# ScalarE copies the turned probabilities of 24 heads and makes W1's high part; the loop is written out

**Profiler page.** How to read it: one execution, slowest core, us unless ns; L and a number is a source line. 1 busy time by engine, 2 the same in 40 slices (tenths; PEclk the granted TensorE clock), 3 DMA queues, 4 the chain that set the end, 5 groups by cost and what they waited for, 6 DMA issues and landing times.

```text
span 1036.8 us, 24585 instructions
## 1 busy us (share of the span) xinstructions
PE 964.7 (93%) x6556; PEld 824.1 (79%) x6556; DVE 772.7 (75%) x2331; ACT 744.8 (72%) x1790; POOL 641.4 (62%) x630
## 2 busy tenths in 40 slices
PE   4888999999999999999999999999999999999954
PEld 3866898788888888788888878888888878888742
DVE  5786677887878787887878797887878788785332
ACT  2265868697886969698886969698796969795521
POOL 2666747866667586666757676666757676651232
PEclk9699999999999999999999999999999999999975
DMA  7689646647455455646455554645545554631100
GB/s 224 163 233 295 197 127 156 193 137 188 159 142 180 139 170 148 189 135 184 156 142 167 161 176 128 208 132 162 175 134 168 164 177 131 204 91 57 47 13 10
DMA packets 162426, 159.62 MB, mean 154 GB/s; under 512 B 22284, under 2 KB 155316, under 8 KB 162388
## 3 DMA queue, kind: packets, MB, share of 16 engines
q1 hardware_dynamic: 156468, 152.87, 50.7%
q10 hardware_dynamic: 5920, 6.29, 2.0%
HBM read 121.27 MB, written 4.24 MB: 121 GB/s over the span
## 4 chain that ended last, share of the span: by engine, by line
issue 31%; POOL 27%; PE 16%; SPq 6%; DMA 5%; DVE 1%; POOLq 1%; ACT 1%; DVEq 0%; ACTq 0%
POOL bias L1365 20%; SPq L493 6%; PE mid_ps L772 4%; DMA bias<-in_fside 4%; PE mid_ps L633 2%; PE end_ps L633 2%; PE mid_ps L640 2%; POOL k_lo L1373 1%; POOL x1T_lo L1378 1%; PE pt_ps L628 1%; PE ctx_ps L717 1%; POOL resid L1386 1%; POOL rsp L1369 1%; POOLq L278 1%; POOL x L1420 1%
## 5 line engine op out<-in xcount | busy, mean ns | idle before, releaser
L1365 POOL TENSOR_TENSOR bias<-bias,mask_add 128x512 f32<-128x512 f32 x256 | 332.0, 1318 | 27.1 <-DMA bias<-in_fside 24.9
L976 ACT ACTIVATE probs<-bias,nmax 128x256 f32<-128x256 f32 x512 | 255.0, 500 | 75.1 <-DVE nmax L1186 74.0
L1186 DVE CUSTOM_DVE_ANT_0 bias<-sc_ps,bias 128x256 f32<-128x256 f32 x512 | 191.3, 417 | 50.0 <-PE sc_ps L699 41.9
L1192 DVE COPY probsT<-pt_ps 128x512 f32<-128x512 f32 x256 | 175.5, 686 | 49.4 <-PE pt_ps L628 48.4
L628 PE MATMUL pt_ps<-ident,probs 128*128 128x128 f32 x1024 | 158.6, 278 | 13.3 <-ACT probs L976 7.0
L628 PEld LDWEIGHTS pt_ps<-ident,probs 128*128 128x128 f32 x1024 | 122.5, 143 | 38.9 <-issue 15.9
L918 ACT ACT_TABLE_LOAD x95 | 121.9, 1283 | 9.6 <-DVE u L1310 6.0
L699 PE MATMUL sc_ps<-k_pad,q_stack 128*128 128x256 f32 x512 | 119.0, 329 | 3.0 <-DVE nmax L1186 2.2
L772 PE MATMUL mid_ps<-woe,hT 128*128 128x256 f32 x512 | 120.8, 379 | 0.9 <-ACT hT L918 0.9
L633 PE MATMUL mid_ps<-x3T,wi 128*128 128x256 f32 x512 | 120.8, 380 | 0.4 <-ACT hT L918 0.4
L772 PE MATMUL mid_ps<-w,hT 128*128 128x256 f32 x512 | 119.7, 381 | 0.5 <-ACT hT L918 0.5
(11 more groups left out here) (183 smaller groups left out, 1906.7 us busy)
## 6 DMA issues: line engine op xcount, KB each, us to landing
bias<-in_fside SPq DMA_DIRECT2D x128, 512.0 KB, 4.0
wi<-in_Wi SPq DMA_DIRECT2D x16, 1024.0 KB, 7.4
woe<-in_Woe SPq DMA_DIRECT2D x16, 1024.0 KB, 5.5
q_stack<-q_hi SPq DMA_DIRECT2D x64, 128.0 KB, 3.2
q_stack<-q_lo SPq DMA_DIRECT2D x64, 128.0 KB, 3.5
k_pad<-k_hi SPq DMA_DIRECT2D x128, 64.0 KB, 2.6
k_pad<-k_lo SPq DMA_DIRECT2D x128, 64.0 KB, 2.6
x_in<-in_x SPq DMA_DIRECT2D x16, 256.0 KB, 2.8
```

The lines of the kernel that those rows point to most:

```text
L976: act.activation(probs[:, h % 4, t, :], bias[:, h // 2 % RING, h % 2, t, :], ACT.Exp, bias=nmax[:, h % 4, t:t + 1], scale=-1.0, accum_out= ...
L1186: dve.tensor_tensor_reduce(b, sc_ps[h % 2][:, t, :], b, -1.0, BIG, ALU.add, ALU.min, nmax[:, h % 4, t:t + 1]).then_inc(s["maxed"], 1)
L1192: dve.tensor_copy(probsT[:, h % (2 * QUADS)], pt_ps[:]).then_inc(s["turned_sb"], 1)
L1365: pool.tensor_tensor(b, b, mask_add[:], ALU.add).then_inc(s["masked"], 1)
```

**Timings so far.**

| | before |
|---|---|
| time, median of 3 | 1044.25 us (1043.79 to 1044.47) |
| the profiled execution: time, span | 1038.81 us, 1036.8 us |
| PE, PEld busy | 964.7 us (93%), 824.1 us (79%) |
| DVE, ACT, POOL busy | 772.7 us (75%), 744.8 us (72%), 641.4 us (62%) |
| chain that ended last | issue 31%, POOL 27%, PE 16%, SPq 6%, DMA 5% |
| mean granted TensorE clock | 0.968 |
| instructions, all engines | 24585 |

**Task.**

```python
# L0, attention and MLP (per batch; 16 heads of 16)
x = _ln(src) * (1 + scale) + shift
scores = (q / 4) @ k.T + attention_bias          # bias: 16 heads x 256 x 256
probs = softmax(where(src_mask, -inf, scores))
x = x + (probs @ v) @ Wo + bo
x = x + _gelu2((_ln(x) * g2 + beta2) @ W1 + b1) @ W2 + b2
# L1, expert MLP by expert_idx
x = ln(gelu(x @ Wi[e] + bi[e]) @ Wo[e] + bo[e] + x) * gamma[e] + beta[e]
# L2: norm over a whole 256 x 256 matrix, silu(scale * norm + shift) @ W_in, the same again @ W_out, + x
# L3: down to 64, gelu, a 64 x 64 expert, up to 256, + x, row norm
```

**Patch.** The table of orders of the ramp is new for every engine. In it ScalarE copies the heads 0.0 to 0.15, 1.0 and the even heads 1.2 to 1.14, DVE the others. ScalarE makes the high part of W1 (`w1h`), DVE only the low part. W1 is loaded ahead of the conditioning weights, and `SP` starts the bias of heads 0.0 and 0.1 ahead of the first columns. The loop's 12 passes are written out, with constants in place of registers; their order of stages is as before.

```diff
 HEAD = {
     "SP": [
-        "rows0 l_cols:0 l_xin:0 l_xin:1 l_bias:0.0 l_bias:0.1 l_rows:0 sq0:0 l_mask:0 sk0:0 sq1:0 l_bias:0.2",
-        "l_cols:1 l_bias:0.3 l_bias:0.4 sk1:0 l_mask:1 l_xin:2 l_bias:0.5 l_bias:0.6 l_wi:0 l_bias:0.7 l_bo:0",
+        "l_bias:0.0 l_bias:0.1 l_cols:0 rows0 l_bias:0.2 l_cols:1 l_xin:0 l_xin:1 sq0:0 sk0:0 l_rows:0 sk1:0",
+        "l_bias:0.3 l_bias:0.4 sq1:0 l_bias:0.5 l_bias:0.6 l_wi:0 l_xin:2 l_bias:0.7 l_mask:0 l_mask:1",
...
     "ACT": [
-        "w_c w_1 trp:0 q:0 c1 k:0 c2 next:0.0 next:0.1 next:0.2 next:0.3 trp:1 next:0.4 next:0.5 next:0.6",
...
+        "w_1 trp:0 w_c c1 q:0 k:0 w1h w_o c2 next:0.0 next:0.1 turn:0.0 next:0.2 turn:0.1 next:0.3 turn:0.2",
+        "next:0.4 turn:0.3 trp:1 turn:0.4 next:0.5 next:0.6 turn:0.5 next:0.7 q:1 turn:0.6 next:0.8 turn:0.7",
...
     "DVE": [
-        "lnp:0 cc np:0 split_qkv trp:0 c0 q:0 lnp:1 k:0 split_w1 c3 vpad:0 next:0.0 next:0.1 next:0.2",
-        "turn:0.0 np:1 turn:0.1 next:0.3 turn:0.2 next:0.4 turn:0.3 trp:1 next:0.5 turn:0.4 next:0.6 next:0.7",
...
+        "lnp:0 cc np:0 split_qkv trp:0 c0 q:0 k:0 split_w1 lnp:1 vpad:0 next:0.0 next:0.1 next:0.2 next:0.3",
+        "next:0.4 np:1 next:0.5 trp:1 next:0.6 next:0.7 next:0.8 q:1 next:0.9 next:0.10 next:0.11 k:1",
...
@@ drive @@
             listed(HEAD[engine])
-            with eng.Fori(last + 1, B + first) as it:
+            for it in range(last + 1, B + first):
@@ PE @@
-                        pe.wait_ge(s["split"], 23)
+                        pe.wait_ge(s["split"], 15)
@@ ACT @@
+            def w1_high():
+                act.wait_ge(s["w_1"], 4 * DMA)
+                for c, tile_ in enumerate(w1_in):
+                    for k in range(DT):
+                        line(w1[0][:, k, c * D:(c + 1) * D], tile_[:, k, :], ACT.Identity, 0.0,
+                             vec[:, VG2 + k:VG2 + k + 1], "w1_high")
+
+            def evacuate(batch, h):
+                at(act, "turned", batch, h + 1)
+                at(act, "pv_done", batch, QUADS * (h // QUADS - 1))
+                act.activation(probsT[:, h % (2 * QUADS)], pt_ps[:], ACT.Copy).then_inc(s["turned_sb"], 1)
...
-            drive(act, "ACT", stages, {"next": softmax}, {"next": EXP_LEAD})
+            drive(act, "ACT", stages, {"next": softmax, "turn": evacuate}, {"next": EXP_LEAD})
@@ DVE split_w1 @@
-                dve.wait_ge(s["w_1"], 4 * DMA)
                 for c, tile_ in enumerate(w1_in):
                     cut = slice(c * D, (c + 1) * D)
                     for k in range(DT):
-                        dve.tensor_scalar(w1[0][:, k, cut], tile_[:, k, :], vec[:, VG2 + k:VG2 + k + 1], None, ALU.mult)\
-                            .then_inc(s["split"], 1)
-                        pro_split[0] += 1
-                        dve.wait_ge(s["split"], pro_split[0])
+                        dve.wait_ge(s["w1_high"], DT * c + k + 1)
                         dve.scalar_tensor_tensor(out=w1[1][:, k, cut], in0=tile_[:, k, :],
...
```

More of the change, by code:

```diff
@@ L403, in build @@
         end_ps = bank("end_ps", [P, 2, S])
-        names = """settled w_cond w_cond2 w_vec w_qk w_v w_1 split w_rows w_o w_2 w_gb w_io w_ad w_ln w_c1 w_c2 w_c3 w_id
+        names = """settled w_cond w_cond2 w_vec w_qk w_v w_1 w1_high split w_rows w_o w_2 w_gb w_io w_ad w_ln w_c1 w_c2 w_c3 w_id
         consts_v consts_p zeroed
@@ L1059, in _ @@
                 tr4=tr4, u1=lambda b: silu(b, 0), u2=lambda b: silu(b, 1), win=win, down=down, exp=exp_,
-                c1=c1, c2=c2,
+                c1=c1, c2=c2, w1h=w1_high,
                 w_c=weights_c, w_1=weights_1, w_o=weights_o, w_2=weights_2, w_mlp=weights_mlp, w_ad=weights_ad)
-            drive(act, "ACT", stages, {"next": softmax}, {"next": EXP_LEAD})
+            drive(act, "ACT", stages, {"next": softmax, "turn": evacuate}, {"next": EXP_LEAD})
         @block.vector
```

**After the run.** The edit saved 0.79% of the run time.

The kernel takes 1033.08 us (median of 5, 1031.17 to 1037.28) against 1043.79 us (median of 5); the ratio is 0.9921, 95% interval 0.9893 to 0.9948. It is faster, by 0.5 to 1.1%; 2.1% was forecast. The profiled execution took 1032.75 us, span 1031.0 us. Measured once more on another occasion it took 1037.5 us against 1043.2 us, ratio 0.9948 (0.9918 to 0.9978).

The account below looks back on a forecast made before the run. The prediction took TensorE to bound the loop but not the ramp, where transfers are saturated and transposes wait for copies. 1044.25 - 14 (loop) - 8 (ramp) = 1022 us, 8 times in 10 between 1006 and 1036.

Parts of the forecast that it names:

- The loop, forecast 1.2 us a pass: Writing out the loop removes register arithmetic and branches; estimated gain 1.2 us a pass, 14 us in 12 passes.
- The order in the loop stays, so nothing larger is to be had there: In the loop, whose stage order is unchanged, no gain larger than the estimated 14 us was expected.
- The ramp, forecast 8 us: From 60 to 100 us, moved copies and W1 work, with earlier bias loads, recover most of TensorE's 8.9 us idle: 8 us.
- The mechanism named: In the ramp, TensorE's transposes waited 8.3 us between 30 and 100 us, 5.2 of them for DVE's copy.
- The copy at 0.58 us on ScalarE: In the ramp, ScalarE copies a tile in 0.58 us against 0.69 on DVE; its 14 us of copies fit its idle time.
- W1's high part, forecast 4 us: In the ramp, ScalarE takes W1's high part from DVE: 4 us of work that fits in its idle time.
- The other side: ScalarE waiting for transposes delays softmax some 0.4 us at 24 heads; ramp grows 10 us, to 1054 us; slower: chance 0.07.
- fetching the longer code: Part of the other side: the written-out loop's code brings no more than it costs to fetch.
- The drain: The tail after the loop was expected to stay as it was, with no gain counted.

**Why the prediction was wrong.**

The direction, and both places where time was to come from, were right; both sizes were too large. Forecast was 1022 us (1006 to 1036), as 14 us from writing out the loop and 8 us from the ramp, against 1044.25 us; measured were 1033.1 us and, again, 1037.5 us.

The main cause of the measured gain is the written-out loop: a pass went from 58.85 to 58.37 us, 5.8 us in 12 passes, because one load of an activation table on ScalarE no longer stands behind a wait. The new ramp gave the rest, by the medians 1 to 4 us. Each half was measured by itself, against 1043 to 1044 us. The loop written out alone in the old kernel took 1039.1 us (ratio 0.9960, 0.9934 to 0.9986). The new ramp with the loop kept, and DVE's loop body at its old place in the code, took 1039.2 us (ratio 0.9963, 0.9928 to 0.9998). Together that is 0.9923; the whole change measured 0.9921 and 0.9948.

- **The loop, forecast 1.2 us a pass.** This is the step that failed, and the term that missed most: 14 us forecast, 5.8 us measured. It was an estimate from gaps put down to issue, and it was larger than all the 1.1 us that TensorE idles in a pass, of which the prediction itself called some real waiting. A pass gained 0.48 us. Nearly all of it has one source: in the loop ScalarE's wait for `u` (the normed input of the silu ahead of `w_in`) sits on a register instruction ahead of the load of the silu table (1.28 us), and with constants the load goes ahead of the wait. With the loop kept and only the two waits ahead of the silu in the other order, a pass took 58.41 us, 5.3 of the 5.8 us. So about 0.04 us a pass is left for all else that writing out does here, register arithmetic and branches among it. That kernel as a whole took 1041.9 us (ratio 1.0004, 0.9975 to 1.0034), as its drain, with the same swap, got 2.8 us longer.
- **"The order in the loop stays, so nothing larger is to be had there"** held for the kernel before. It missed what the change protects: with the new ramp and the loop kept, DVE's shorter code before the loop moved its body from instructions 622 to 914 to 574 to 866, five more packets of instructions came at each jump back (76 in all against 21), DVE stood still there for 3.2 to 4.1 us, and the kernel took 1091.4 us. With 48 idle instructions ahead it was 1039.2 us. Ramp and loop were thus not two separate changes.
- **The ramp, forecast 8 us, "the larger part" of the 8.9 us that TensorE idled from 60 to 100 us.** It gave about 4 us by the new ramp with the loop kept (interval 0.2 to 7.5 us), and 1 to 4 us by the whole change against the loop written out alone. TensorE's idle time in that stretch was 7.3 us after. The mechanism named, transposes that wait for the copy, is there, but between 30 and 100 us those waits shrank only from 8.3 to 6.7 us. Before the change DVE's copy ended 5.2 us of them and ScalarE's exp 3.1; after it DVE's copy ended 2.2, ScalarE's copy 4.3 and the exp 0.2. So the wait for a copy went from 5.2 to 6.5 us, and what shrank was the wait for the exp. That ScalarE had room by its busy share said nothing on when.
- **The copy at 0.58 us on ScalarE** was right: 0.59. So was W1's high part, forecast 4 us: its eight pieces took 3.6 us. The copies do gain: put back on DVE in the same ramp, the transposes waited 11.9 us and the kernel took 1041.0 us (ratio 0.9984).
- **The other side** (ScalarE waits for the transposes, some 0.4 us at each head, and the ramp grows by 10 us to 1054 us) came in its first half: ScalarE stood 7.0 us ahead of 18 copies between 30 and 100 us, 0.39 us for each. Its price did not come. The exps' own wait for DVE fell at the same time from 26.4 to 12.8 us, and the kernel was faster. Nor did fetching the longer code cost what it brought: the packets of instructions rose from 38 to 116, and a pass still gained 0.48 us.
- **The drain** was rightly left out. It was 3.1 us shorter in the trace after, but its code is the same, and over eight traces with that code it took 142.5 to 146.1 us. The two drains of 146 us had a mean granted clock of 0.54 and 0.59 over their last 43 us, the others 0.64 to 0.75.

What the traces don't show is where the ramp's gain arises. In the trace of the kernel before the ramp ended at 184.5 us, after at 187.6 us. The ends follow the clock from 20 to 60 us: the old ramp ended at 184.5, 190.7 and 194.1 us with a mean granted clock of 0.70, 0.57 and 0.50, the new one at 186.1, 187.6 and 189.0 us with 0.62 and at 190.8 us with 0.53. Between the three old ones, straight lines give 188.3 us at 0.62 and 192.6 us at 0.53, so I estimate from these that the new ramp is 1 to 2 us shorter at a like clock. How that divides between W1's high part, the order of transfers and the copies stays open. The start of the new ramp may cost something: with the conditioning product back between the projections, the clock was 0.70 and the ramp ended at 183.5 us in the one trace, but the median over ten runs, 1034.9 us, doesn't tell it from the changed kernel.

**What to carry to other kernels.**

Before writing out a loop for the sake of branches, look at where each wait stands against what could run ahead of it: a swap of two waits got nine tenths of the loop's gain per pass, and the same swap lost 2.8 us where the code was already written out. If a loop stays, count each engine's instruction packets after any change ahead of it; a jump back that fetches code again can cost more than the change brings. An engine's idle share tells that a job fits, not that it will be done in time: price a moved copy by when its input is ready and by what stands ahead of it in that engine's order.

**What the runs showed of the hardware.**

- The place of a loop body in the code matters. On DVE a body of 292 instructions stood still 3.2 to 4.1 us behind each of 11 jumps at 574 to 866, with five more packets of instructions each time, and not at all at 622 to 914. The pass was 63.17 against 58.83 us.
- Where a wait stands against a load of ScalarE's table decides whether the 1.28 us of the load are hidden. From the end of `u` to the activation it was 1.39 us with the wait ahead of the load and 0.94 us with the load ahead of the wait.
- The same ramp code ended at 184.5 us in the kernel before and at 194.1 us in the one with only the loop written out. From 20 to 60 us TensorE's mean granted clock was 0.70 in the first and 0.50, all at the 1.2 GHz level, in the second (columns as in the earlier trace rows):

```profile
20.00:60.00 40.00, 33.57 (x197) 31.45 (x198) 28.72 (x76) 13.52 (x46) 23.50 (x20) 0.70 0.59 165
```

```profile
20.00:60.00 40.00, 34.96 (x158) 33.79 (x159) 23.10 (x53) 7.56 (x25) 20.01 (x17) 0.50 0.43 119
```

- In the kernel before the clock rose between 24 and 25 us, TensorE having been busy without a gap since 21.45 us, and fell between 31 and 32 us, right behind 0.95 us of idle time. The Trainium skill, "TensorE: Matmul & The Clock Gate", Part 1, says that activity releases the throttle; this rise agrees. The kernel with only the loop written out doesn't: there TensorE was busy without a gap from 21.35 to 35.16 us, and the clock stayed at 0.50; the measurement decides. In the changed kernel TensorE idled 0.9 us ahead of the k projection, from 25.8 us, and the clock stayed low to 48 us. What decided between these is not shown, so a ramp needs several traces before 5 us of it mean anything.
